# Decoder layer with expert routing: masks on VectorE, an earlier first load, router logits kept on chip

## The chip, the cores and the metric

One core of one Trainium2 chip. The metric is the device time of one execution in microseconds; the kernel before takes 2158.2 us (median of 3 runs, 2157.67 to 2158.58). Engines: PE is TensorE, DVE is VectorE, ACT is ScalarE, POOL is GpSimd, SP is SyncE, which here issues most of the transfers. Each engine runs its own instructions in order and waits on semaphores for the others.

## The reference

A decoder layer on x of 16 sequences (B) by 256 tokens (T) by 512 (D), all in fp32: causal self-attention with 16 heads of 32, a layer norm, attention to a context with a mask of valid positions, a layer norm, then 8 experts, of which each takes the 512 tokens with its highest routing probability, and a last layer norm.

```
x = layernorm(x + self_attention(x))            # self_attention returns out + x
x = layernorm(x + cross_attention(ctx, ctx, x, mask))
route_prob = softmax(x @ Ws + bs).T             # 8 experts x 4096 tokens
route_vals, routes = top_k(route_prob, 512)
h = gelu(x[routes] @ W1 + b1);  out = (h @ W2 + b2) * route_vals
x = layernorm(x + scatter_add(out))
```

Self-attention adds minus infinity above the diagonal before the softmax; cross-attention replaces energies by -1e20 where the mask is 0.

## The kernel before

**Two phases.** `attention_phase` handles one sequence after another, `expert_phase` the router and the experts; between them all engines meet. Nearly all products keep fp32 accuracy by splitting each factor into a high and a low fp32r part and adding three products (high-high, high-low, low-high). ScalarE or GpSimd makes the high part by a copy, VectorE or GpSimd the low part by a subtraction. Other products are plain fp32.

**Iterations and slots.** Every engine runs `steps(body)`: iterations i = -1 to 17, of which 3 to 13 are a hardware loop. One iteration has a self slot (`fill_first`) and a cross slot (`fill_second`), each with 16 places p, one per head. The self slot of iteration i does self-attention of sequence i, the cross slot cross-attention of sequence i-1. In place p TensorE issues the scores of head p+2 (`scores`), transposes the probabilities of head p (`transpose_probs`), then the filler: matmuls for other sequences' projections. At p = 0, 4, 8, 12 it also weighs the values of four heads (`weigh`, 32 output columns per head, so four column groups of the array), and at p = 2, 6, 10, 14 it transposes the spread sums. VectorE takes the row maximum of head p+1 (`row_max`), copies the transposed probabilities of head p-1, or ScalarE does, and has its own filler; ScalarE exponentiates head p (`exponentiate`). So a head passes TensorE, VectorE, ScalarE, TensorE, VectorE or ScalarE, TensorE.

**Filler banks.** Three PSUM banks take the filler's results in the order of `FILLS`; TensorE may begin a use when the bank's last use is emptied (`emptied`), and readers wait for `full`. The x2 transposes go to bank 0, the logits to bank 2; q0, k0 and wo0 use bank 0, q1 and wo1 bank 1, k1 bank 2.

**Mask.** In a self slot `scores` adds -1e30 above the diagonal by two more products, a bf16 identity by a bf16 causal tile of 128x128 (L415), and VectorE takes two plain reductions (L650, L651). Both score products (L411) are 256 columns wide, though of the first only 128 are read later. In a cross slot VectorE's `tensor_tensor_reduce` (L646) adds a mask to the PSUM tile, writes it back and takes the extreme in one go; the scores have the opposite sign there, so the exponential has scale -1.

**Stacking.** q and k of a sequence lie in SBUF by 128 rows of four heads. SyncE issues 32 transfers of 128 KB per kind and iteration (`stack`), which put the high and low parts of one head on top of each other; first q, when q1's bank is emptied, then k.

**Start.** SyncE loads wq and wk in halves into raw tiles, of which two are xln and x1; then wv, wo, wox, ws, lnwb, bo, bs, and 12 small blocks of the cross weights. ScalarE waits for all four halves, scales and copies, VectorE subtracts (L636). Only then (`wsplit` 4) x of sequence 0 is loaded into xln (L336). Before anything else TensorE waits for all weights, then `fuse_cross` multiplies cross weights together (L536 to L541), with ScalarE's copies between.

**Router.** TensorE takes the logits of a sequence in two instalments, at p = 2 and 3 of the cross slot, four fp32 products of 8 output columns by 256 tokens summed in PSUM (L529); ScalarE adds the bias (L884), SyncE stores them to DRAM. The expert phase loads them all, TensorE transposes them in 32 pieces of 8x128 (L1214), and VectorE starts on the softmax (L1320). A search of ten rounds follows on VectorE (L1339), which finds each expert's threshold, then slot numbers (L1369), then `vals`, five columns of bf16 for each token and expert (L1372 to L1378), and the pick of the rows (L1244), after which GpSimd gathers them (L1585). VectorE splits the first w1 and w2 groups (L1403, L1408) beside the gather.

## Time and profile before

| | us |
|---|---|
| median of 3 runs | 2158.2 |
| profiled execution | 2161.0 |
| span of the profile | 2159.3 |
| TensorE busy | 1964.4 (91%) |
| VectorE busy | 1305.1 (60%) |
| ScalarE busy | 1087.3 (50%) |
| GpSimd busy | 375.7 (17%) |

The span begins with the first instruction of any engine and ends with the last. The attention phase takes the first 1290 us, the router's own work the next 93, the experts the rest. Within the attention phase an iteration with all its parts takes about 74.1 us. Busy time is counted once where instructions of an engine overlap; the duration of a matmul includes its way through the array, so the distance of two starts says what one costs in a stream. The records of a plain fp32 product come in two, each with its own weight load; those of an fp32r or bf16 product in one.

### The profile page before, as it was taken

How to read it: one execution, taken by the hardware profiler on the slowest of the kernel's cores; microseconds unless marked ns; L12 is line 12 of the kernel's file. 1: busy time of each engine (PE TensorE's matmuls, PEld its weight loads, DVE VectorE, ACT ScalarE, POOL GpSimd, SP SyncE). 2: the span in 40 equal slices, each digit the busy share in tenths (PEclk: the TensorE clock that was granted, in tenths of full speed). 3: DMA queues.
4: the chain of work that ended last, by engine and by line, in shares of the span. 5: the costliest groups of instructions: out<-in, count | busy, mean ns of one | idle time of the engine just before them, and what ended most of it. 6: DMA issues, size and time to landing. Idle time of an engine off the chain costs nothing. (4 is left out here: it accounts for less than half of the span.)

```text
span 2159.3 us, 42272 instructions
## 1 busy us (share of the span) xinstructions
PE 1964.4 (91%) x13055; PEld 1471.9 (68%) x13055; DVE 1305.1 (60%) x3558; ACT 1087.3 (50%) x3081; POOL 375.7 (17%) x476
## 2 busy tenths in 40 slices
PE   4889999999999999999999871699999999999995
PEld 3656776776677667767766440487878788787884
DVE  1357677777777776777777647544453454445466
ACT  2455666566566656665665430234444343444441
POOL 1111212122212212121221200101011020101033
PEclk9899999999999999999999985699999999999998
DMA  5366556665756665566657411233241443324284
GB/s 161 98 165 147 145 151 148 162 160 138 168 137 159 151 160 142 151 146 164 159 128 159 119 64 65 78 117 103 98 132 68 139 129 128 102 97 122 77 278 175
DMA packets 103956, 291.10 MB, mean 135 GB/s; under 512 B 22088, under 2 KB 28616, under 8 KB 95304
## 3 DMA queue, kind: packets, MB, share of 16 engines
q1 hardware_dynamic: 96648, 272.32, 45.9%
q0 software_dynamic: 7232, 17.83, 3.1%
q8 instruction: 40, 0.66, 0.1%
q14 instruction: 36, 0.29, 0.0%
HBM read 122.16 MB, written 33.69 MB: 72 GB/s over the span
## 5 line engine op out<-in xcount | busy, mean ns | idle before, releaser
L810 ACT ACTIVATE pr<-head,nmax 128x256 f32<-128x256 f32 (+1 forms) x1024 | 450.1, 452 | 145.2 <-DVE nmax L651 105.2
L427 PE MATMUL head<-ident,pr 128*128 128x128 f32 x1792 | 286.6, 277 | 20.9 <-ACT pr L810 20.6
L1540 ACT ACTIVATE h<-h,b1t 128x512 f32<-128x512 f32 x128 | 88.0, 687 | 402.6 <-PE h L1287 402.6
L1427 DVE TENSOR_TENSOR h_lo<-h,h_hi 128x512 fp32r<-128x512 f32 x128 | 88.8, 694 | 330.7 <-ACT h_hi L1544 330.7
L659 DVE COPY pt<-head 128x512 f32<-128x512 f32 (+1 forms) x320 | 202.3, 632 | 111.5 <-PE outT L443 110.5
L646 DVE CUSTOM_DVE_ANT_0 head<-head,maskb 128x256 f32<-128x256 f32 x512 | 206.8, 446 | 68.5 <-PE head L411 67.7
L427 PEld LDWEIGHTS head<-ident,pr 128*128 128x128 f32 x1792 | 201.3, 141 | 35.1 <-ACT pr L810 33.1
L810 ACT ACTIVATION_READ_ACCUMULATOR pr<-head,nmax 128x1 f32 x1024 | 212.8, 208 | 0.0
L1257 PE MATMUL y<-w_hi,h_hi 128*128 128x512 f32 x512 | 205.6, 402 | 0.5
L411 PE MATMUL head<-ks_self,qs_self 128*128 128x256 f32 x512 | 173.9, 421 | 32.2 <-DMA ks_self<-kp_lo 21.0
L1287 PE MATMUL h<-fxt_hi,w_hi 128*128 128x512 f32 x512 | 200.7, 392 | 1.4 <-DVE fxt_lo L1416 1.4
L1287 PE MATMUL h<-fxt_lo,w_hi 128*128 128x512 f32 x512 | 200.0, 391 | 0.0
L1257 PE MATMUL y<-w_hi,h_lo 128*128 128x512 f32 x512 | 199.8, 390 | 0.0
L1287 PE MATMUL h<-fxt_hi,w_lo 128*128 128x512 f32 x512 | 199.7, 390 | 0.0
L1257 PE MATMUL y<-w_lo,h_hi 128*128 128x512 f32 x512 | 199.5, 390 | 0.0
L411 PEld LDWEIGHTS head<-ks_self,qs_self 128*128 128x128 f32 x512 | 90.0, 193 | 136.3 <-issue 79.9
L939 POOL COPY rspread<-rinv 128x256 f32<-128x256 f32 x128 | 50.9, 398 | 679.8 <-DVE rinv L663 679.8
L819 ACT COPY pt<-head 128x384 f32<-128x384 f32 (+1 forms) x192 | 99.5, 518 | 70.3 <-PE head L427 69.9
L509 PE MATMUL fill<-wv,xtf 128*128 128x512 f32 x256 | 132.4, 601 | 0.0
L466 PE MATMUL fill<-wox,ot_cross 128*128 128x512 f32 x256 | 128.1, 610 | 0.9 <-DVE ot_cross L669 0.9
L411 PE MATMUL head<-ks_cross,qs_cross 128*128 128x256 f32 x512 | 122.2, 321 | 6.2 <-DMA qs_cross<-xt_lo 6.2
L466 PE MATMUL fill<-wo,ot_self 128*128 128x512 f32 x256 | 125.2, 603 | 0.0
(224 smaller groups left out, 4093.2 us busy)
## 6 DMA issues: line engine op xcount, KB each, us to landing
w1raw<-in_w SPq DMA_DIRECT2D x32, 1024.0 KB, 5.2
w2raw<-in_w SPq DMA_DIRECT2D x32, 1024.0 KB, 4.9
qs_self<-qp_hi SPq DMA_DIRECT2D x128, 128.0 KB, 2.4
qs_self<-qp_lo SPq DMA_DIRECT2D x128, 128.0 KB, 2.4
ks_self<-kp_hi SPq DMA_DIRECT2D x128, 128.0 KB, 2.4
ks_self<-kp_lo SPq DMA_DIRECT2D x128, 128.0 KB, 2.4
ks_cross<-kp_hi SPq DMA_DIRECT2D x128, 128.0 KB, 2.4
ks_cross<-kp_lo SPq DMA_DIRECT2D x128, 128.0 KB, 2.4
```

The lines of the kernel that those rows point to most:

```text
L411: last = nc.tensor.matmul(s[:, t * T:(t + 1) * T], qs[kind][:, h % HG, h // HG, t * P:(t + 1) * P], ks[kind][:, h % HG, h // HG, :], start ...
L427: last = nc.tensor.transpose(hb[h % HG][:, col:col + P], pr[h % 2][:, t * T + k * P:t * T + (k + 1) * P], ident[:])
L466: last = nc.tensor.matmul(ps[:, :], ot[kind][:, c, t * P:(t + 1) * P], w[:, c, :], start=c == 0, stop=c == C - 1)
L509: last = nc.tensor.matmul(ps[:, :], xtf[:, c, t * P:(t + 1) * P], wv[:, c, :], start=c == 0, stop=c == C - 1)
L646: last = nc.vector.tensor_tensor_reduce(out=part, in0=part, in1=maskb[:, t, :], scale=1.0, scalar=TOP, op0=ALU.add, op1=ALU.min, accum_out ...
L659: nc.vector.tensor_copy(pt[h % HG][:, 0:w], hb[h % HG][:, 0:w]).then_inc(copied[False], 1)
L810: last = nc.scalar.activation(pr[h % 2][:, t * T:t * T + w], hb[h % HG][:, t * T:t * T + w], ACT.Exp, scale=-1.0 if kind == "cross" else 1 ...
L819: nc.scalar.copy(pt[h % HG][:, 0:w], hb[h % HG][:, 0:w]).then_inc(copied[True], 1)
L1257: last = nc.tensor.matmul(yp[s][:, :], hp[k][a][:, s * P:(s + 1) * P], w2[g % 2][x][:, m, :], start=f == 0 and n == 0, stop=f == FC - 1 an ...
L1287: last = nc.tensor.matmul(hps[k][:, :], w1[g % 2][a][:, c, m * P:(m + 1) * P], xt[x][:, c, :], start=c == 0 and n == 0, stop=c == C - 1 an ...
L1427: nc.vector.tensor_tensor(hp[f % 2][1][:], h[:, :], hp[f % 2][0][:].bitcast(F32), ALU.subtract).then_inc(h_split, 1)
L1540: nc.scalar.activation(h[:, :], hps[f % 2][:, :], ACT.Gelu_apprx_tanh, bias=b1t[:, e, f:f + 1]).then_inc(gelu, 1)
```

## The change

- **Masks.** The causal products and the identity tile in bf16 go. `causal` becomes 128x256 in bf16 (zeros, then the triangle with +1e30), wq is scaled by the negative factor, and `row_max` does for self heads what it did for cross heads, with 128 columns for the first half of the rows and 256 for the second. The first score product of a self head is now 128 columns wide. The exponential has scale -1 throughout.
- **Logits.** `ws` is padded with zeros to 32 columns per chunk, and the four chunks go to four column groups of one bank, not summed; `parted` takes them with the bias, two fp32 transposes (`turn_logits`, p = 6) bring tokens onto partitions, and VectorE sums the four parts into `lgt`, an SBUF tile that lives through both phases (`sum_logits`, p = 7). Store, reload and the 32 transposes go.
- **Places.** q1, k0 and k1 move one place ahead, as do wo0's products and the copies and subtractions that belong to them; wo1 has its two first parts at p = 13.
- **Start.** The raw tiles are others, so x of sequence 0 is loaded third, after wq; each half has its own semaphore; lnwb and wv come next. VectorE's four subtractions come after the scaling of x; TensorE waits for weights where it needs them. `fuse_cross` moves to iteration 0, cross slot, p = 13.
- **Expert phase.** GpSimd makes `iota`, `vals` and the first low parts of w1 and w2; VectorE keeps the rest.

```diff
-CAUSAL = -1.0e30
+CAUSAL = 1.0e30
...
-            for n, w in enumerate(("wq", "wk")):
-                for k in range(2):
-                    sp.dma_start(raws[2 * n + k], io[w][:, :, k * T:(k + 1) * T]).then_inc(ld_qk, 16)
-            sp.dma_start(wv[:], io["wv"]).then_inc(ld_w, 16)
+            for n in range(4):
+                w, k = ("wq", "wk")[n // 2], n % 2
+                sp.dma_start(raws[n], io[w][:, :, k * T:(k + 1) * T]).then_inc(ld_qk[n], 16)
+                if n == 1:
+                    sp.dma_start(xln[:, :, :], io["x"][0].rearrange("(t p) d -> p t d", p=P)).then_inc(ld_x, 16)
...
-            sp.wait_ge(wsplit, 4)
-            sp.dma_start(xln[:, :, :], io["x"][0].rearrange("(t p) d -> p t d", p=P)).then_inc(ld_x, 16)
...
-                    was_emptied(sp, i, "logit")
-                    sp.dma_start(d3, logits).then_inc(stored_logits, 16)
...
-            pe.wait_ge(consts_pool, 4)
-            pe.wait_ge(wsplit, 4)
-            pe.wait_ge(ld_w, 16 * (7 + 3 * HG))
+            pe.wait_ge(consts_pool, 5)
...
                 for t in range(TT):
-                    last = nc.tensor.matmul(s[:, t * T:(t + 1) * T], qs[kind][:, h % HG, h // HG, t * P:(t + 1) * P], ks[kind][:, h % HG, h // HG, :],
+                    w = P if kind == "self" and t == 0 else T
+                    last = nc.tensor.matmul(s[:, t * T:t * T + w], qs[kind][:, h % HG, h // HG, t * P:(t + 1) * P],
+                                            ks[kind][:, h % HG, h // HG, 0:w],
                                             start=t == 0, stop=True, skip_group_check=True)
-                if kind == "self":
-                    for t in range(TT):
-                        last = nc.tensor.matmul(s[:, t * (T + P):t * (T + P) + P], identb[:], causal[:],
-                                                start=False, stop=True, skip_group_check=True)
...
+            def router_logits(i):
+
+                ps, is_full = fill_bank(i, "logit")
+                for k in range(2):
+                    was_emptied(pe, i, f"x2t{k}")
+                for c in range(C):
+                    last = nc.tensor.matmul(ps[HD * c:HD * (c + 1), 0:T], ws[:, c, :], x2t[:, c, :], start=True, stop=True,
+                                            skip_group_check=True)
+                last.then_inc(is_full, 1)
+
+            def turn_logits(i):
+
+                was_emptied(pe, i, "logit")
+                ps, is_full = fill_bank(i, "lt")
+                for t in range(TT):
+                    last = nc.tensor.transpose(ps[:, t * P:(t + 1) * P], parted[:, t * P:(t + 1) * P], ident[:])
+                last.then_inc(is_full, 1)
...
+                if isinstance(i, int) and i == 0 and p == 13:
+                    fuse_cross()
+                    pe.wait_ge(fused_sb, 1 + C)
+                    pe.wait_ge(wsplit, 5)
...
+                for t in range(TT):
+                    w = P if kind == "self" and t == 0 else T
+                    blocked = maskb[:, t, :] if kind == "cross" else causal[:, T - w:T]
+                    part = hb[h % HG][:, t * T:t * T + w]
+                    last = nc.vector.tensor_tensor_reduce(out=part, in0=part, in1=blocked, scale=1.0, scalar=TOP,
+                                                          op0=ALU.add, op1=ALU.min, accum_out=nmax[:, h, t:t + 1])
...
+            def sum_logits(i):
+
+                filled(dve, i, "lt")
+                nc.vector.tensor_reduce(lgt[:, i - 2, :, :],
+                                        bank("lt")[:, 0:T].rearrange("p (t c m) -> p t m c", t=TT, c=C)[:, :, 0:E, :],
+                                        AX.X, ALU.add).then_inc(frees("lt"), 1)
...
+                if p == 8 and isinstance(i, int) and i == FIRST:
+                    for n in range(4):
+                        low_weights(n)
...
+            pool.wait_ge(prob_done, 1)
+            nc.gpsimd.tensor_copy(vals[:, :, :, 2], prob[:, :, :]).then_inc(vals_done, 1)
...
+            pool.wait_ge(w1_high, 1)
+            nc.gpsimd.tensor_tensor(w1[0][1][:], w1raw[0][:], w1[0][0][:].bitcast(F32), ALU.subtract).then_inc(w1_split, 1)
+            pool.wait_ge(w2_high, 1)
+            nc.gpsimd.tensor_tensor(w2[0][1][:], w2raw[0][:], w2[0][0][:].bitcast(F32), ALU.subtract).then_inc(w2_split, 1)
```

## Rows read from the trace of the kernel before

**Rows 1.** Windows: start:end, length, busy (records) PE, PEld, DVE, ACT, POOL, PEclk, DMA, GB/s.
```profile
562.00:594.00 32.00, 30.75 (x228) 20.13 (x227) 23.71 (x63) 19.90 (x72) 6.66 (x13) 1.00 0.64 152
594.00:636.00 42.00, 41.76 (x323) 31.96 (x322) 30.16 (x103) 27.16 (x96) 8.92 (x10) 1.00 0.59 153
...
1283.00:1356.00 73.00, 12.21 (x66) 7.30 (x66) 48.98 (x266) 5.70 (x7) 2.30 (x9) 0.53 0.21 78
```
**Rows 2.** Timeline of TensorE, self slot: start, duration, engine, line, output<-inputs, count, [idle before <-releaser].
```profile
570.56 0.50 PE L411 MATMUL head<-ks_self,qs_self 128*128 128x256 f32 x2 [0.74 <-DVE pt L659]
...
573.02 0.29 PE L415 MATMUL head<-causal,identb 128*128 128x128 bf16 x2
573.14 0.50 PE L427 MATMUL head<-ident,pr 128*128 128x128 f32 x3
...
577.29 0.55 PE L427 MATMUL head<-ident,pr 128*128 128x128 f32 x3 [0.22 <-ACT pr L810]
```
**Rows 3.** Timeline of VectorE, a self head and a cross head.
```profile
577.06 0.28 DVE L650 TENSOR_REDUCE nmax<-head 128x1 f32<-128x128 f32 x1
577.26 0.41 DVE L651 TENSOR_REDUCE nmax<-head 128x1 f32<-128x256 f32 x1
577.59 0.41 DVE L669 TENSOR_TENSOR ot_self<-outT,rsb 128x256 f32<-128x256 f32 x1
...
594.39 0.42 DVE L646 CUSTOM_DVE_ANT_0 head<-head,maskb 128x256 f32<-128x256 f32 x1
...
595.11 0.41 DVE L669 TENSOR_TENSOR ot_self<-outT,rsb 128x256 f32<-128x256 f32 x1
```
**Rows 4.** Groups by form: line, engine, operation, xcount, busy us, mean ns, idle before.
```profile
L509 PE MATMUL fill<-wv,xtf 128*128 128x512 f32 x256 | 132.4, 601 | 0.0
...
L996 POOL TENSOR_TENSOR xt_lo<-ctxt,xt_hi 128x1024 fp32r<-128x1024 f32 x16 | 37.7, 2354 | 2.0
...
L541 PE MATMUL head<-wox,x 128*128 128x512 f32 x6 | 4.6, 905 | 0.0
```
**Rows 5.** Timeline of TensorE, cross slot.
```profile
601.94 1.03 PE L529 MATMUL fill<-qp_hi,ws 128*8 128x256 f32 x4
...
607.72 1.07 PE L443 MATMUL outT<-pt,v_cross 128*32 128x256 f32 x16
...
611.16 0.38 PE L452 MATMUL outT<-ident,rspread 128*128 128x128 f32 x2
```
**Rows 6.** Timeline of all engines, the first 36 us.
```profile
10.37 1.06 ACT L786 ACTIVATE xln<-xln 128x1024 f32<-128x1024 f32 x1 [8.29 <-DMA x<-in_wk]
...
22.03 0.69 DVE L672 BATCH_NORM_STATS2 stats_y<-xln 128x6 f32<-128x512 f32 x1 [3.97 <-DMA xln<-in_x]
...
24.95 1.00 DVE L679 TENSOR_SCALAR xln<-xln,mv_y,rstd_y 128x512 f32<-128x512 f32 x2 [1.21 <-POOL rstd_y L933]
...
29.51 0.60 PE L474 MATMUL fill<-ident,xln 128*128 128x128 f32 x4
...
35.59 0.36 PE L497 MATMUL fill<-xt_hi,wq_hi 128*128 128x256 f32 x1
```
**Rows 7.** Timeline of TensorE, end of iteration 0.
```profile
114.54 0.80 PE L411 MATMUL head<-ks_self,qs_self 128*128 128x256 f32 x2 [6.16 <-DMA ks_self<-kp_lo]
```
**Rows 8.** Timeline of all engines, between the phases.
```profile
1284.53 3.50 PE L529 MATMUL fill<-qp_hi,ws 128*8 128x256 f32 x8 [0.33 <-ACT qp_hi L833]
...
1298.10 0.42 DVE L1320 TENSOR_REDUCE rmax<-tp 128x32 f32<-128x256 f32 x1 [7.15 <-PE tp L1214]
```
**Rows 9.** Timeline of all engines, end of the router.
```profile
1351.18 0.23 DVE L1372 CAST vals<-tile_id 128x32 bf16<-128x32 int32 x1
...
1355.42 0.42 DVE L1381 COPY slott<-tp 128x256 f32<-128x256 f32 x1
...
1365.69 2.99 POOL L1585 DMA_INDIRECT xin<-x_rows,nidx  x1 [72.69 <-DVE nrv L1395]
```
**Rows 10.** Timeline of VectorE beside a GpSimd subtraction.
```profile
591.61 2.33 DVE L679 TENSOR_SCALAR x<-x,mv_x,rstd_x 128x512 f32<-128x512 f32 x2
```

More of the change, by code:

```diff
@@ L224, in attention_phase @@
         fp = [ctx.enter_context(nc.psum_tensor(f"fill{k}", [P, 512], F32)) for k in range(3)]
-        ld_qk = sem("ld_qk")
+        ld_qk = [sem(f"ld_qk{n}") for n in range(4)]
+        ld_ln = sem("ld_ln")
+        ld_wv = sem("ld_wv")
         ld_w = sem("ld_w")
@@ L277, in attention_phase @@
         raws = [t[:, :, :].rearrange("p t d -> p (t d)").rearrange("p (c n) -> p c n", c=C)
-                for t in (xln, x1, x1res, x2)]
+                for t in (v["cross"], x1res)] + [ot[k][:, :, :] for k in ("self", "cross")]
+        bdraw = x2[:, 1, 0:3 * P].rearrange("p (n e) -> p n e", n=3)
         bdturn = x2[:, 0, 0:3 * P].rearrange("p (n e) -> p n e", n=3)
@@ L632, in _, with low_weights @@
             nc.vector.memset(half[:], -0.5).then_inc(consts_dve, 1)
-            for n in range(4):
+            def low_weights(n):
                 dve.wait_ge(wsplit_hi, n + 1)
@@ L639, in row_max @@
             def row_max(i, kind, h):
-                s = hb[h % HG]
-                if kind == "cross":
-                    hold(dve, scored, heads_before(i, kind) + h + 1)
-                    for t in range(TT):
-                        part = s[:, t * T:(t + 1) * T]
-                        last = nc.vector.tensor_tensor_reduce(out=part, in0=part, in1=maskb[:, t, :], scale=1.0, scalar=TOP,
-                                                              op0=ALU.add, op1=ALU.min, accum_out=nmax[:, h, t:t + 1])
-                else:
-                    dve.wait_ge(scored, heads_before(i, kind) + h + 1)
-                    nc.vector.tensor_reduce(nmax[:, h, 0:1], s[:, 0:P], AX.X, ALU.max, negate=True)
-                    last = nc.vector.tensor_reduce(nmax[:, h, 1:2], s[:, T:2 * T], AX.X, ALU.max, negate=True)
+                if kind == "self" and h == 0 and isinstance(i, int) and i == 0:
+                    dve.wait_ge(consts_pool, 5)
+                hold(dve, scored, heads_before(i, kind) + h + 1)
+                for t in range(TT):
[4 more added lines that the diff above has]
+                                                          op0=ALU.add, op1=ALU.min, accum_out=nmax[:, h, t:t + 1])
                 last.then_inc(maxed, 1)
@@ L1210, in _ @@
         def _(pe):
-            pe.wait_ge(consts, 3)
-            pe.wait_ge(ld_logits, 16)
-            for n in range(NT):
-                last = nc.tensor.transpose(tp[:, n * E:(n + 1) * E], lg[:, n * P:(n + 1) * P], idn[0:E, 0:E])
-            last.then_inc(lg_t, 1)
+            pe.wait_ge(consts, 2)
             pe.wait_ge(ld_b1, 16)
```

180 lines of the change are left out of this document (87 added, 93 removed).

## The prediction

> **What bounds the kernel now.** I read the windows first, then TensorE's timeline, then the waits. In a steady iteration (74.1 us; self slot 32 us, cross slot 42 us) TensorE has work for 30.75 of 32 us and 41.76 of 42 us, VectorE for 23.71 and 30.16 [rows 1]. So TensorE's instruction stream sets the pace of the attention phase, and a step taken off it is worth its own start-to-start time, unless TensorE then waits. It waits in two places of a self slot, 0.74 us for VectorE's copy and 0.22 us for ScalarE's exponential [rows 2]: short chains over the other engines which don't shrink when TensorE does. The ramp before the first scores, the router between the phases and the ends of both are chains of latency, where nothing runs beside the work shown. The expert phase after the first gather is TensorE at full rate and the change leaves it alone.
>
> **1. Causal mask off TensorE.** Each of the 256 self heads loses two bf16 products of 128 columns. The pair holds TensorE from 573.02 to 573.14, 0.12 us [rows 2]; 16 heads make 1.92 us of an iteration. Two stretches are latency chains: from the first of them (spreading of sums, ScalarE copies, VectorE, then the copy that TensorE awaits for 0.74 us) one or two pairs are given back, and the same before the 0.22 us wait. I give back 0.45 us and keep 1.47 us, over 15 iterations 22 us. The first iteration, partly paced by transfers, gives 1 us. Together 23 us; bounds 15 (half given back) and 31 (256 x 0.12).
>
> **2. The mask on VectorE.** A self head's two row maxima go from 577.06 to 577.59, 0.53 us; a cross head's two masked ones go from 594.39 to 595.11, 0.72 us, for 2 x 256 columns [rows 3]. The new self pair is 128 + 256 columns. At VectorE's slope between the two old reductions (0.20 and 0.33 us apart) a narrow one saves 0.13 us, so 0.59 us: 0.06 us more per head, 1 us more per self slot, where VectorE has 8 us without work [rows 1]. It lies beside TensorE's work except in the two chains, where it is in the 0.45 us above. If that cover were gone, it would cost 256 x 0.06 = 15 us.
>
> **3. Score products of 128 columns.** With the mask gone, the first of a head's two fp32r products shrinks from 256 to 128 columns. No fp32r product under 256 columns is in the trace. Below: it follows the columns, 0.05 us less per head, 13 us in all. Above: it runs at the pace of plain fp32, whose 512-column product is two records of 0.43 us pitch each (601 ns busy) [rows 4], 1.67 ns per column: 0.21 us against 0.12 us for the 256-column fp32r product, 0.10 us more per head, 25 us in all. I take zero, since the weight load ahead of each product stays as long as it is and would sit in the place of the columns saved.
>
> **4. Router logits.** Now two instalments per iteration, four records of 128x8 weights, 1.03 us each; the weighing of values runs four column groups at once, 16 records in 1.07 us, two products per group; a pair of fp32 transposes takes 0.38 us [rows 5]. New: one product per group, half of 1.07 us, plus one pair of transposes: 2.06 - 0.53 - 0.38 = 1.15 us less. Thirteen full iterations, and two near the end at half value as TensorE waits there: 14 x 1.15 = 16 us. If the groups did not run together, the four products would cost 2.06 us as now and the transposes would make it 5 us slower; the 16 records in 1.07 us speak against that. The sum on VectorE is one reduction of 64 outputs, at most the 0.28 us of a 128-column one, behind a wait that stands one slot after the transposes; queued behind it is the row maximum of head 9, which TensorE needs a slot later. The Trainium skill, TensorEngine Tiling (Array Packing), Key Properties, says a change of tiling mode drains the array; this would add a gain for one instalment fewer, which the sum does not count.
>
> **5. Projections one place earlier.** The same matmuls, so no TensorE time. The k0 fill now begins in place 5, one place after VectorE empties q0's bank, in place of two; ScalarE and VectorE are in order there and done before their exponential of head 5, so I see no new wait. SyncE's stacking of q and k starts 2 us earlier and loses its wait on the logits. Zero; 0 to +0.4 us per iteration if the bank is late.
>
> **6. The start.** x is issued behind the weight splits now, and VectorE starts on it at 22.03; it is scaled by 25.95, its transposes begin on TensorE at 29.51, after the fusing of the cross weights, and the q projection at 35.59 [rows 6]. Four 512 KB loads are in by 10.37, where ScalarE starts [rows 6]. As the third of five in the queue x should be in a load's time (about 1.5 us) sooner, at 8.9. Statistics, root and scaling took 3.9 us from 22.03; so transposes at 12.9, and the 6.1 us from 29.51 to 35.59 give 19.0. TensorE then is not warmed by the fusing: fp32 records of 512 columns took 905 ns there against 601 ns later [rows 4]; I add 2 us: 21.0 in place of 35.6, that is 14.6 us. Bounds 10 (the values' weights late, the slow clock all the way) and 17. VectorE's four low parts of 1024 columns (at 1.04 ns per column about 1.1 us each) come after the scaling of x and end near 17.5, still before the projections.
>
> **7. Fusing in iteration 0.** It moves to place 13 of the second slot, before scores which today wait 6.16 us for the stacked keys, at 114.54 [rows 7]. Fusing takes some 8 us (its eight wide records of 905 ns fill most of it), ahead of it go eight records of output projection, 3.4 us at 0.43 us pitch [rows 4], behind it the rest. TensorE would come to the first scores about 2 us late, but with its projections done, and the stacks of the later heads arrive one group after another anyway. Zero; -2 to +4.
>
> **8. Between the phases.** The old tail is 3.50 us of logit products from 1284.53, then a copy, a store, a reload and 32 transposes, until the first maximum at 1298.10; the granted clock averages 0.53 there, mostly the low level [rows 1, 8]. New: products about 1285.0 to 1286.0 (four groups at once), copy 0.5, transposes 0.7, sum 0.3 (estimates from the like operations [rows 3, 5], the transposes at the low clock): 1287.6. The phase can end then, if the stores of x2 are in, which are issued before the logit products. VectorE sets its constants (some 0.8 us) and reduces at 1288.6: 9.5 us; bounds 6 and 10.
>
> **9. Router preparation on GpSimd.** VectorE's list from 1351.18 to the copy at 1355.42 leaves; the transposes it then waits for need some 0.75 us from 1351.3 (a pair at the low clock): 3.4 us less. VectorE also drops two weight splits beside the first gather, which took 2.99 us of GpSimd's time [rows 9], later ones under 1 us: 0 to 2.7 us, I take 1.5. Against it: GpSimd now does two subtractions of 2048 columns, by the 2354 ns of its 1024-column one [rows 4] about 4.4 us each, while VectorE runs its search; two VectorE scalings took 2.33 us, not 1.0, beside such a GpSimd subtraction [rows 10]. The search has small VectorE operations in every 4.4 us round, so each of the two can hold it once: +3 us, bounds 0 and +9. The Trainium skill, SBUF — State Buffer, Who interferes with whom, says the two engines share a port pair under an exclusive lock, and that a VectorE tensor_tensor with both inputs in SBUF contends with GpSimd's reads. By that the small additions of the search would be held; the scaling row agrees for its kind.
>
> **Sum.** -23 - 16 - 14.6 - 9.5 - 3.4 - 1.5 + 3 = -65.0 us. The profiled execution took 2161.0 us (span 2159.3), 2.8 us above the median of 2158.2; on the median the forecast is 2093.2 us.
>
> **Rivals.** (a) The 128-column fp32r product runs at the fp32 pace: +25 us, 2118. For it: nothing in the trace shows it cheap, and the old kernel computes 128 unused columns. Against it: none shows it dear. (b) TensorE's shrinkage turns into waits: half of parts 1 and 4 come back as longer waits on VectorE's copy, +20 us, 2113. For it the two existing waits [rows 2]; against it VectorE's and ScalarE's free quarter. (c) Slower: the masked maxima are paid on TensorE's path in every head. If the operation and its read-out don't overlap on a PSUM tile of a self head, a pair costs 1.17 us, 0.64 us more; 256 of them, all on the path, are 164 us, against gains of 65: 2257. It decides from 65 / 256 = 0.25 us per head. Against it: cross slots run the same operation and TensorE waits little there. (d) The starting gain is lost, as the fuse in iteration 0 gives it back: 2106.
>
> **How the numbers follow.** Forecast 0.55, its own range 2078 to 2104; (a) 0.24; (b) 0.09; (d) 0.06; (c) 0.02; more gain than bounded 0.04. The low end is the forecast less 13 (part 3), 3 (contention), 3 (start) and 2 (others), about 2072; the high end is (a) with the start's lower bound, 2122. A difference of 0.2% (4 us) is what a measurement of this kernel can tell. All cases but (c) and a sliver lie below: faster 0.97, same 0.01, slower 0.02.
>
> **What would show it.** Steady iterations of 71.5 us (74.1 - 1.47 - 1.15); no causal product, the 128-column score product about 0.12 us apart from its neighbour, 0.21 us under (a); four logit records overlapped in some 0.55 us; TensorE's waits in the self slot no more than 0.5 us longer; q projection near 21, first scores about 14 us sooner; first maximum of the router some 9.5 us sooner after the last x2 scaling; search rounds of 4.4 us but for one or two longer ones. I am wrong if iterations stay above 73 us or the ramp gains under 8 us.

## The result and the profile after

The kernel after takes 2123.3 us (median of 4 runs, 2121.5 to 2125.6) against 2157.9 for the one before in the same runs: ratio 0.9839, 95% interval 0.9827 to 0.9851. The forecast was 2093.2 with a range from 2072 to 2122, so the change brought 36 of the 65 us forecast, and the time lies just above the range. The profiled spans are 2122.9 and 2159.3 us. Cut at events that both traces have:

| stretch | before | after | difference | forecast |
|---|---|---|---|---|
| first instruction to the q projection | 35.6 | 21.7 | -13.9 | -14.6 |
| to the first kx product (end of iteration 0) | 86.9 | 82.2 | -4.7 | -1 |
| 15 iterations, kx to kx | 1093.3 | 1079.2 | -14.1 | -37 |
| to the last scaling of x2 | 67.3 | 66.9 | -0.3 | -1 |
| to the router's first maximum | 15.0 | 6.4 | -8.6 | -9.5 |
| to the first counting pass | 4.7 | 7.1 | +2.4 | 0 |
| to the last counting pass | 41.9 | 50.0 | +8.1 | +3 |
| to slott | 10.7 | 7.3 | -3.4 | -3.4 |
| to the first expert product | 27.9 | 23.9 | -4.0 | -1.5 |
| experts | 775.9 | 778.2 | +2.3 | 0 |

(kx: a head of the cross keys' projection, the first filler of a self slot.) The ramp and the phases' border came out near the forecast; the iterations gave a little over a third of theirs, and the search lost more. (The experts' 2.3 us don't belong to the change: with it, other kernels below take 774.1 to 776.8 us for them.)

A whole steady iteration as a window (columns as in [rows 1]); the two windows there add up to 74 us with 72.51 us of TensorE's work:

```profile
538.30:611.60 73.30, 70.37 (x521) 50.66 (x519) 53.63 (x197) 47.09 (x167) 15.59 (x22) 1.00 0.64 154
```

The iteration shrank by 0.85 us, not by 2.6, though TensorE's busy time fell by 2.1 us. What grew is its waits. For the same iteration (waits of TensorE: what it waited for, us in total, times, longest), first before, with 1.4 us, then after, with 2.8 us:

```profile
PE head L427 <- ACT pr L810: 0.7, 3, 0.3
PE head L411 <- DVE pt L659: 0.7, 1, 0.7
...
PE head L420 <- ACT pr L827: 1.3, 4, 0.4
PE head L407 <- DVE pt L665: 0.8, 1, 0.8
PE fill L526 <- ACT qp_hi L850: 0.5, 1, 0.5
PE outT L436 <- DVE pt L665: 0.2, 1, 0.2
```

TensorE's timeline of the same iteration, a self head and the logits, answering to [rows 2, 5]:

```profile
539.44 1.07 PE L436 MATMUL outT<-pt,v_cross 128*32 128x256 f32 x16 [0.23 <-DVE pt L665]
540.44 0.50 PE L407 MATMUL head<-ks_self,qs_self 128*128 128x128 f32 x2
540.77 0.49 PE L420 MATMUL head<-ident,pr 128*128 128x128 f32 x3
...
547.45 0.50 PE L407 MATMUL head<-ks_self,qs_self 128*128 128x128 f32 x2 [0.80 <-DVE pt L665]
...
578.67 0.64 PE L526 MATMUL fill<-qp_hi,ws 128*32 128x256 f32 x8 [0.51 <-ACT qp_hi L850]
579.24 0.38 PE L492 MATMUL fill<-xt_hi,wq_hi 128*128 128x256 f32 x1
```

The pair of score products hands over after 0.33 us, with no causal pair behind it (before: 0.46 with it). The eight logit records hold TensorE for 0.57 us, the length forecast, but a new wait of 0.51 us stands ahead of them. The self slot's wait for VectorE's copy is nearly that of before (0.80 against 0.74). So TensorE's own savings are there, and still the iteration is long. A part of the answer is on VectorE, whose timeline at the turn of the iteration is this:

```profile
535.08 0.68 DVE L665 COPY pt<-head 128x512 f32<-128x512 f32 x1
538.00 0.30 DVE L656 CUSTOM_DVE_ANT_0 head<-head,causal 128x128 f32<-128x128 f32 x1 [2.24 <-issue]
538.22 0.14 DVE L656 DVE_READ_ACCUMULATOR2_ANT nmax<- 128x1 f32 x1
538.22 0.47 DVE L656 CUSTOM_DVE_ANT_0 head<-head,causal 128x256 f32<-128x256 f32 x1
538.60 0.14 DVE L656 DVE_READ_ACCUMULATOR2_ANT nmax<- 128x1 f32 x1
538.60 0.69 DVE L665 COPY pt<-head 128x512 f32<-128x512 f32 x1
```

The masked pair takes 0.60 us, as forecast (0.59). Before it VectorE sits idle for 2.24 us, and nothing that another engine did ends it. The sequencers' own instructions of the loop's line in that window show where the time is (name, count, duration, first and last start):

```profile
L287 DVEq COMPARE_BRANCH  x1: 63/63/63, 534.8 to 534.8; - x1
...
L287 DVEq FUSED_REGOPS  x1: 63/63/63, 537.8 to 537.8; - x1
```

From VectorE's loop branch to its next instruction 3.0 us pass. In the kernel before it is 0.29 us (559.0 behind 558.7), and no engine takes over 0.35 us at a turn of the loop:

```profile
L287 DVEq COMPARE_BRANCH  x1: 56/56/56, 558.7 to 558.7; - x1
L287 DVEq FUSED_REGOPS  x1: 63/63/63, 559.0 to 559.0; - x1
```

The DMA queues of the window 380 to 750 us (five turns) in the kernel after have a second queue (packets, MB, share):

```profile
q1 hardware_dynamic: 23186, 56.99, 63.8%
q14 instruction: 26, 0.21, 0.2%
```

In the kernel before, the same window shows `q1` alone: nothing is fetched in the loop. Here some five packets of code are fetched at each turn, one of them between 534 and 538.5 us, where the gap is. That VectorE waits for code is the reading which the experiments below test.

The start and the border, answering to [rows 6, 8, 9]:

```profile
9.45 0.69 DVE L678 BATCH_NORM_STATS2 stats_y<-xln 128x6 f32<-128x512 f32 x1 [8.51 <-DMA xln<-in_x]
...
12.36 1.00 DVE L685 TENSOR_SCALAR xln<-xln,mv_y,rstd_y 128x512 f32<-128x512 f32 x2 [1.21 <-POOL rstd_y L951]
...
21.67 0.38 PE L492 MATMUL fill<-xt_hi,wq_hi 128*128 128x256 f32 x1
...
1331.10 1.22 POOL L1608 DMA_INDIRECT xin<-x_rows,nidx  x1 [56.96 <-DVE nrv L1401]
```

And the router, timeline of all engines, where VectorE meets GpSimd (compare [rows 10]):

```profile
1259.08 2.82 DVE L1340 COPY probr<-prob 128x128 f32<-128x128 f32 x2
1259.46 0.93 POOL L1587 CAST vals<-tile_id 128x256 bf16<-128x256 int32 x1
...
1265.19 4.50 POOL L1602 TENSOR_TENSOR w_lo<-w1raw,w_hi 128x2048 fp32r<-128x2048 f32 x1
1265.51 0.48 DVE L1352 TENSOR_SCALAR_CACHE_REDUCE hits<-probt,cand 128x256 bf16<-128x256 f32 x1
...
1266.31 3.41 DVE L1355 TENSOR_SCALAR step<-step 128x7 int32<-128x7 int32 x1
...
1269.65 4.50 POOL L1604 TENSOR_TENSOR w_lo<-w2raw,w_hi 128x2048 fp32r<-128x2048 f32 x1
...
1269.83 4.33 DVE L1360 TENSOR_TENSOR digit<-kept,unit 128x1 int32<-128x1 f32 x1
```

Two VectorE steps of 0.17 us last until the GpSimd subtraction beside them ends, 3.4 and 4.3 us, and the round takes 11.66 us in place of 4.41. The counting passes between (0.48 us) aren't held at all.

### The profile page after: what moved, and what is told of

The parts are those of the page before. It is cut to its first block and busy times, and to the rows that moved or that the text cites. A ratio compares the mean times of both kernels' runs of the same rounds, so it can differ in the third digit from the quotient of the medians.

```text
span 2122.9 us, 41930 instructions
## 1 busy us (share of the span) xinstructions
PE 1918.6 (90%) x12543; PEld 1442.6 (68%) x12543; DVE 1312.7 (62%) x4062; ACT 1089.6 (51%) x3081; POOL 391.2 (18%) x486
## 5 line engine op out<-in xcount | busy, mean ns | idle before, releaser
L656 DVE CUSTOM_DVE_ANT_0 head<-head,causal 128x128 f32<-128x128 f32 (+1 forms) x512 | 173.5, 379 | 49.4 <-PE head L407 25.8
L407 PE MATMUL head<-ks_self,qs_self 128*128 128x128 f32 (+1 forms) x512 | 167.9, 410 | 27.8 <-DMA ks_self<-kp_lo 15.7
L656 DVE DVE_READ_ACCUMULATOR2_ANT nmax<- 128x1 f32 x1024 | 145.2, 142 | 1.3
L407 PE MATMUL head<-ks_cross,qs_cross 128*128 128x256 f32 x512 | 129.5, 335 | 7.5 <-DMA qs_cross<-xt_lo 7.4
```

Source lines behind the costliest of these rows:

```text
L407: last = nc.tensor.matmul(s[:, t * T:t * T + w], qs[kind][:, h % HG, h // HG, t * P:(t + 1) * P], ks[kind][:, h % HG, h // HG, 0:w], start ...
L656: last = nc.vector.tensor_tensor_reduce(out=part, in0=part, in1=blocked, scale=1.0, scalar=TOP, op0=ALU.add, op1=ALU.min, accum_out=nmax[: ...
```

## The experiments

All times are medians, and an iteration is the mean of iterations 4 to 13, the ten that begin behind a turn of the loop. Where an expectation counts VectorE's loop body as 230, 250, 262 and 265 instructions, repeated clears and scalings were folded into one; unfolded it is 234 (before), 254, 266 (both b_pad32 and b_mask) and 269 (after). These counts, and the places in the program worked out from them, leave out the waits on semaphores that are instructions of their own. With them an iteration has 270 records of VectorE in the trace of before, 302 in b_pad32's, 318 in b_mask's and 321 in the kernel after's.

**b_mask: the masks alone** (the part of the diff in `scores`, `row_max`, `causal`, the signs; on the kernel before).

> The kernel before with its masks moved alone: the causal matmul pair gone from TensorE, VectorE adds the causal tile and takes the maximum in one pass, first query tile's product 128 columns wide. Everything else as before. Theory of the prediction (TensorE's stream paces, 0.09 us kept per head): the iteration falls from 74.15 to about 72.7 us, the total from 2158 to 2133 to 2139 us. Rival (the 0.12 us per head comes back as waits, for VectorE's longer maximum and ScalarE's exp behind it): iteration 73.4 to 73.8 us, total 2146 to 2152 us, and TensorE's idle time in the self slot grows from about 1 us to about 2 us.

2155.8 us, ratio 0.9985 (0.9976 to 0.9995); iteration 74.26 us, if anything longer. Both theories were wrong about the size. Place by place (from one head's transposes to the next head's) TensorE gains 0.06 to 0.14 us in most of the self slot, and loses 1.23 us in one, the second after the loop's turn:

```profile
555.09 0.30 DVE L645 CUSTOM_DVE_ANT_0 head<-head,causal 128x128 f32<-128x128 f32 x1 [3.28 <-PE head L411]
```

```profile
556.51 1.07 PE L440 MATMUL outT<-pt,v_cross 128*32 128x256 f32 x16 [1.32 <-DVE pt L654]
```

VectorE's first maximum behind the branch is late, its copy behind that too, and TensorE waits 1.32 us for the copy. VectorE's branch costs 3.1 us here as well. (The profile names TensorE as what the maximum waited for; the scores it needs had started at 550.97, so the branch is the cause.)

**a_full: the width of the first score product.**

```diff
-                    w = P if kind == "self" and t == 0 else T
+                    w = T
```

> The kernel after with one width changed: the self slot's first score product is 256 columns wide again (128 in the kernel after); maximum and exp still read 128. If a product of 128 columns costs TensorE what one of 256 does, nothing moves: iteration 73.3 us, total within 2 us of 2123. If the narrow one runs at its width, the pair of score products takes 0.06 us more in each of 256 heads, up to 15 us in all: 2130 to 2138 us. If the narrow one is at the slow pace of fp32 (rival of the prediction), the full one is faster: 2100 to 2110 us.

2123.5 us, iteration 73.43. The pair of score products takes 0.34 or 0.35 us with the wide one and 0.33 with the narrow one, and the total doesn't move: rival (a) falls, and part 3's zero stands.

**a_lows: GpSimd's two subtractions back on VectorE**, behind the first expert's indices (`low_w1(0, 0)`, `low_w2(0, 0)` in, GpSimd's two out).

> The kernel after with the low parts of the first two weight tiles subtracted on VectorE behind the first expert's indices again, as in the kernel before; GpSimd no longer makes its two subtractions of 2048 columns beside the search. Theory of contention: the first search round falls from 11.7 to about 4.5 us, the first gather grows again from 1.2 to about 3 us and the second from 0.95 to 1.6 us, so the total is 2123 less 7.2 plus 2.5, about 2118 us. Rival (the first round is long for another reason, such as the first pass over its code): the round stays near 11.7 us and the total is 2124 to 2127 us.

2122.5 us. The first round is 4.54 us, so the subtractions were its 7.1 us; but from the row indices (`nidx`) to the first product 18.5 us pass in place of 14.4 (first gather 2.99 again). So 4.1 of the 7.1 us are lost again in the gather. The 3 us that should be left don't show in the total, which is 0.8 us lower with intervals that overlap.

**a_places: the projections at their old places** (the part of the diff in `fill_second` for q1, k0, k1, wo0, wo1 undone on the three engines).

> The kernel after with the cross slot's projections back at the places of the kernel before (second query projection at heads 4 to 6, key projections at 6 to 8 and 9 and 10, output projection from 11), on TensorE, VectorE and ScalarE alike; router logits stay as in the kernel after. If the moved places are what ate the gain of the cross slot (steps of 3.3 us where the stream before had 2.6), the iteration falls from 73.3 to 72.3 to 72.8 us and the total to 2107 to 2115 us. If they are free (the prediction's 0), total within 2 us of 2123. If they were moved for a reason (a bank or a copy comes late otherwise), the total rises by 3 to 8 us.

2126.8 us (0.9858, 0.9842 to 0.9874, which overlaps the 0.9839 of the kernel after), iteration 73.72 against 73.30: no gain, and the iteration is longer, for the reason of b_mask. The places that were changed take 0.8 us less, but the place behind the turn is 1.1 us longer, since with the earlier places TensorE came to that place later and waited only 0.23 us for the late VectorE. The moved places covered the branch. Two effects of opposite sign had to be parted.

**b_pad20 and b_pad32: a longer VectorE loop body without masked maxima.**

```diff
                     filler(i, p)
+                    if not isinstance(i, int) and (H if kind == "cross" else 0) + p < 32:
+                        nc.vector.memset(spare[:, n:n + 1], 0.0)
```

The one below 32 is 20 in b_pad20.

> The kernel before (masks still on TensorE) with 20 clears of a spare column (128x1) added to VectorE's loop body, one behind each of the first 20 heads of an iteration: the body grows from 230 to 250 instructions, its work by 20 x 0.06 = 1.2 us per iteration, which VectorE's idle time holds. Theory (in the kernel after and in the one with the masks alone, VectorE's first maximum behind the loop's turn starts 2 to 3 us late because the body, 265 and 262 instructions, has outgrown what is kept of the code): at 250 nothing is late yet, iteration 74.1 to 74.3 us. Rival (each added instruction costs, or the masked maxima themselves make the turn slow): the gap at the turn is proportional, near 1.5 us, or not there with either padding.

> As the padding by 20, with 32 clears: the body has 262 instructions, as many as the kernel with the masks alone, but no masked maximum in the self slot. Theory (size of VectorE's loop body decides): VectorE sits idle for about 3 us behind the loop's turn, TensorE waits about 1.2 to 1.5 us for it, iteration 75.3 to 75.7 us against 74.15, total up by 12 to 17 us. Rival (the masked maxima decide, not the count): no gap, iteration 74.1 to 74.4 us. If the place of the body in the program decides and not its size, either padding can show the gap or none.

2161.0 and 2158.2 us (one run each), iterations 74.33 and 74.32, branch 0.28 us in both. 266 instructions cost nothing here and 3 us in b_mask. Against the theory of size this speaks only by that count; with the waits b_mask has 16 more (318 against 302), and what settles it is b_pad32_shift and a_shift below.

**a_unroll and b_mask_unroll: the loop written out.**

```diff
-LOOP = (3, B - 2)
+LOOP = (B - 2, B - 2)
...
-            with eng.Fori(*LOOP) as i:
-                body(i)
```

> The kernel after with the eleven looped iterations written out: no turn of a loop, waits against constants, the same order of work. Theory of the loop's turn: VectorE's gap of 2 us at each turn goes, iterations 72.7 us as the one behind the loop in the kernel after has, total 2123 less 11 x 0.6, about 2116 us. Rival (the gap is no matter of the loop): iterations stay at 73.3 us, total 2121 to 2126 us. If a straight program costs more in fetching code than the loop did, the total is above 2126 us.

> The kernel before with its masks moved alone, and the looped iterations written out. If the mask's removal is worth what the prediction took (1.47 us per iteration) and the loop's turn ate it, iterations are 72.7 to 73.0 us and the total is 2155.8 less 11 x 1.4, about 2140 us. If it never was worth that, iterations stay at 73.9 to 74.3 us and the total at 2150 to 2158 us.

2118.3 us (0.9806) and 2142.3 us (0.9919, 0.9901 to 0.9937). Undisturbed iterations take 72.71 us with the whole change (five of the ten) and 72.50 with the masks alone (two of the ten). The others are up to 1.6 us longer, so the mean of the ten is 73.10 and 73.24 us. The masks alone are worth 16.5 us in total once the loop is gone, where they were worth 3.2 in it. In the one long iteration of a_unroll that I followed, TensorE waits 1.25 us for the stacked keys behind one slow issue of SyncE (1.53 in place of 0.59 us).

**b_pad32_shift: the same body at another place of the program** (98 clears more in the written-out iterations 0 to 2).

> The kernel before (masks on TensorE) with VectorE's loop body padded by 32 clears as before, and 98 more clears spread over iterations 0 to 2 ahead of the loop: VectorE's loop now lies at instructions 495 to 761 of its program, where the kernel with the masks alone has it (397 to 663 without the 98). Theory (the place of the loop in VectorE's code decides whether its start is still at hand at the branch): the instruction behind the loop's branch comes 3 us after it instead of 0.29 us, and the iteration grows from 74.3 to 75.3 us or more. Rival (the masked maxima in the body decide): 0.3 us behind the branch, iteration 74.3 us.

2165.7 us (one run), iteration 75.02, branch 3.0 to 3.3 us at each turn, and the instruction queue is there:

```profile
q14 instruction: 25, 0.20, 0.2%
```

Not a single instruction of the loop differs from b_pad32, and it has no masked maximum in a self slot. The place of the loop in VectorE's code decides.

**a_shift, a_places_shift, a_serial_shift: the branch's cost taken away** (158 clears ahead of the loop in each).

```diff
+                    for _ in range(2):
+                        if isinstance(i, int) and 0 <= i < LOOP[0] and moved[0] < 158:
+                            nc.vector.memset(spare[:, moved[0]:moved[0] + 1], 0.0)
+                            moved[0] += 1
                     filler(i, p)
```

> The kernel after with 158 clears of a spare column (128x1) spread over VectorE's iterations 0 to 2, ahead of the loop, nothing else: its loop lies at instructions 654 to 923 instead of 496 to 765. The three iterations may grow by 0 to 3 us in all. Theory of place: the branch costs 0.3 instead of 3.0 us, loop iterations fall from 73.3 to 72.7 us, total 2123 less 7 plus up to 3, about 2117 us. Rival (masked maxima, or a body over some size): the branch still costs 3 us and the total is 2123 to 2127 us.

2115.0 us, ratio 0.9806 (0.978 to 0.9832), iteration 72.88:

```profile
L289 DVEq COMPARE_BRANCH  x1: 56/56/56, 534.2 to 534.2; - x1
L289 DVEq FUSED_REGOPS  x1: 63/63/63, 534.6 to 534.6; - x1
```

The body has 321 records, as many as in the kernel after, and at this place its turn costs nothing extra: size alone doesn't decide. 158 useless instructions make the kernel 8 us faster by the medians; the intervals of the two ratios still overlap, and of these 8 us the ten iterations carry 4.2. The search gains 1.0 us too: its rounds take 4.38 in place of 4.49 us.

> As the shifted kernel after, and the cross slot's projections at the places of the kernel before. The branch's 3 us hid what the places cost: without them this kernel should have the iteration of its written-out one, 72.4 us or less, against 72.7 with the places of the kernel after: total 3 to 8 us below the shifted kernel after. If the places cost nothing, the two are within 2 us of each other.

2109.5 us, ratio 0.9768 (0.9752 to 0.9785), iteration 72.11. With the branch out of the way the moved places cost 0.77 us per iteration, and with the old places the branch costs 1.6 us (73.72 against 72.11), not 0.4. TensorE's timeline of a_shift shows where the places lose:

```profile
596.52 0.60 PE L422 MATMUL head<-ident,pr 128*128 128x128 f32 x4
596.96 1.02 PE L461 MATMUL fill<-wo,ot_self 128*128 128x512 f32 x2
597.42 0.80 PE L409 MATMUL head<-ks_cross,qs_cross 128*128 128x256 f32 x2
598.56 0.66 PE L422 MATMUL head<-ident,pr 128*128 128x128 f32 x4 [0.34 <-ACT pr L833]
599.05 1.88 PE L461 MATMUL fill<-wo,ot_self 128*128 128x512 f32 x4
600.37 0.80 PE L409 MATMUL head<-ks_cross,qs_cross 128*128 128x256 f32 x2
601.01 0.60 PE L422 MATMUL head<-ident,pr 128*128 128x128 f32 x4
```

The new places cut the output projection into six pieces, the old ones into five, and two places now hold a single chunk of it and no other filler. The first of them, from 596.52 to 598.56, takes 2.04 us, though its work is worth 1.54: 0.44 for four transposes, 0.86 for two records at a pitch of 0.43, 0.24 for the pair of score products. TensorE comes early for the probabilities and ScalarE's exponential isn't ready. This is 0.50 of the 0.77 us. The other, from 606.35 to 607.90, takes 1.55 us and waits for nothing, so being short isn't enough by itself. Another 0.13 us goes in a third short place, from 589.38 to 590.91, where six projection records take 1.52 us in place of the 1.39 us that six take in a_places_shift. The trace names no wait there.

The cut itself is free. It looks as if the pair of score products behind the wide plain fp32 records cost 0.64 us (600.37 to 601.01) and not 0.24, but its recorded start lies 0.03 us behind that of the last wide record, so 0.40 of that record's 0.43 us are in the 0.64. From 599.05 to 601.01 there are 1.96 us, which is four records of 0.43 and a pair of 0.24.

The third, with the router products in one column group:

```diff
-  matmul(ps[HD * c:HD * (c + 1), 0:T], ws[:, c, :], x2t[:, c, :], start=True, stop=True, ...)
+  matmul(ps[0:HD, 0:T], ws[:, c, :], x2t[:, c, :], start=c == 0, stop=c == C - 1)
```

> As the shifted kernel after, with the four router products in one column group (accumulated in rows 0 to 31 of the bank, the same eight passes) instead of four groups side by side; the other rows of the copied tile stay zero. If the column groups run side by side and the path through them matters (the prediction: 1.1 us per iteration), iterations grow from 72.7 to 73.5 to 73.9 us. If the time is lost again in waits of the cross slot anyway, they stay within 0.3 us of 72.7.

2138.7 us (one run), iteration 74.10. The eight records take 1.84 us in one group, from 586.68 to the next product at 588.52, against 0.57, and the column groups are worth 1.22 us per iteration.

**a_quiet: GpSimd's router work in the counting stretches** (the semaphore `chain` rises by 6 in each round).

```diff
+            pool.wait_ge(chain, 6)
             nc.gpsimd.tensor_copy(iota[:, :], iota32[:, :]).then_inc(consts, 1)
...
-            nc.gpsimd.tensor_tensor(w1[0][1][:], w1raw[0][:], ..., ALU.subtract).then_inc(w1_split, 1)
+                for half_ in range(2):
+                    pool.wait_ge(chain, 6 * n_r)
+                    n_r += 1
+                    cs = slice(2 * half_, 2 * half_ + 2)
+                    last = nc.gpsimd.tensor_tensor(w[0][1][:, cs, :], raw[0][:, cs, :], ..., ALU.subtract)
```

> The kernel after with GpSimd's router work moved in time only: its casts of the constants and of the probabilities wait for the search to begin, and its two subtractions of 2048 columns are cut into four of 1024, one in the counting stretch of each of rounds 4 to 7. Theory (a VectorE clear, copy or integer step waits while GpSimd works, a counting pass of the search does not): the pair of copies ahead of the search takes 0.45 instead of 2.8 us, all rounds take 4.4 to 4.6 us, the gathers keep 1.2 and 0.95 us; total 2123 less 7.2 less 2.4, about 2113 us. Rival (GpSimd slows any VectorE work beside it): rounds 4 to 7 grow by 1 to 2 us each and 4 to 8 us of it are lost again.

2115.7 us (one run). Ahead of the search 4.7 us (7.1), all rounds 4.48 to 4.54, gathers 1.22 and 0.95. Four subtractions lie beside counting passes, and nobody waits:

```profile
1279.32 2.35 POOL L1612 TENSOR_TENSOR w_lo<-w1raw,w_hi 128x1024 fp32r<-128x1024 f32 x1 [2.79 <-DVE cand L1349]
```

**a_xlate: x loaded last again** (its load behind wox and `wsplit_hi` 4).

> The kernel after with its first x loaded last again: behind the output weights, and after the high parts of the q and k weights. If the early load is what brought the first projection from 35.6 to 21.7 us, the projection starts at 33 to 37 us and the total is 2135 to 2139 us. If the split of the weights behind x and the moved fuse carried it, the projection starts before 30 us.

2132.4 us (one run), first projection at 32.5 us. The early load is 10.9 of the ramp's 13.9 us. The other 3 should be TensorE no longer fusing first, and the moved splits; no run takes these apart.

**a_places3_shift: the logits one head later.**

> The shifted kernel after with the projections at the places of the kernel before, and the eight router products one head later (head 3 instead of 2). At head 2 TensorE waits 0.51 us for ScalarE's copy of the second half of x2's columns. If that wait is what the logits give back, it goes and the iteration falls from 72.11 to 71.6 to 71.9 us. If the products only meet another full place, it stays within 0.1 us of 72.11 or rises.

2108.4 us (one run), iteration 72.22. The wait of 0.51 us at the logits goes, and at the same head one of 0.48 us for ScalarE's exponential appears: the place is short now, and ends on the longest chain of the two.

**b_shift: which edge of the loop counts** (98 clears ahead, body of before).

> The kernel before with the 98 clears ahead of the loop alone: VectorE's loop keeps its 234 instructions and lies at 495 to 729. The loops that paid 3 us began at 495 or 496 and ended at 761 or 765; those that paid 0.3 us lay at 397 to 631, 397 to 663 and 654 to 923. If it is the start that is too early for what is still held (start at 495), the branch costs 3 us here too. If it is the end (761 and later) that passes into a further block of code while the start is still in an earlier one, it costs 0.3 us here and the instruction queue moves nothing during the loop.

2159.1 us (one run), iteration 74.31, branch 0.29 us. From the same start the longer loop pays and the shorter one doesn't: 495 to 729 costs nothing, 495 to 761 costs 3 us. The end alone isn't it either, as a_shift's loop ends at 923 and pays nothing.

**best1 and best0: the parts together**, with the fuse in iteration -1 (best1) or where the kernel after has it (best0).

> The kernel after with four edits: VectorE's loop shifted by 158 instructions (branch 0.3 instead of 3 us), projections at the places of the kernel before, GpSimd's router work in the counting stretches, and the fuse of the cross weights at the end of iteration -1, where TensorE waits 10.5 us for the stacked keys, instead of in iteration 0. Sum from the single runs: 2109.5 (shift and places) less 9.5 (GpSimd) less 3 to 7 (iteration 0 without the fuse, 68 instead of 61 to 65 us), so 2093 to 2098 us. If the fuse delays the first scores by what it saves, 2099 to 2101 us.

> The kernel after with three edits: VectorE's loop shifted by 158 instructions, projections at the places of the kernel before, GpSimd's router work in the counting stretches of the search. The fuse stays in iteration 0 as in the kernel after. Against the version with the fuse in iteration -1 (2098.3 us): iteration 0 loses the wait of 6.3 us for the stacked keys that came back there, and gains the fuse's own 5 to 6 us, so 0 to 4 us less, 2094 to 2098 us. If the early fuse was free, 2098 to 2101 us.

2098.3 us (ratio 0.9719, 0.9702 to 0.9735) and 2098.3 us (0.9723, 0.9705 to 0.974). Both beat the kernel after by 25 us, and the two can't be told apart. From the first scores to the first kx product best1 takes 63.8 us, with a wait of 6.3 us for the stacked keys, and best0 59.9. An iteration of best0 as a window:

```profile
534.60:606.70 72.10, 69.74 (x526) 50.56 (x522) 55.38 (x198) 47.16 (x168) 15.61 (x22) 1.00 0.63 156
```

## Why the prediction was wrong

The mechanism of the forecast, TensorE's stream sets the pace and a step taken off it is worth its time, held for the masks, the start and the border between the phases. Four steps failed: the masked maxima taken as free on VectorE (part 2), the moved places at zero (part 5), the contention at +3 us (part 9), and the logits' full size (part 4). The runs that undo the first three one after another go from 2123.3 to 2115.0 (a_shift), 2109.5 (a_places_shift) and 2098.3 us (best0), that is 25 of the 30 us missed. The first two of these sizes are less sure than the sum, since the intervals of neighbours overlap there. By its own sign, iterations above 73 us (73.30), the prediction failed too.

Per iteration the way from before to after is 74.15, less 1.35 (masks: from the scores of one self slot's head 0 to those of the cross slot's head 0, before against a_places_shift), less 0.69 (logits: the rest down to 72.11 in a_places_shift), plus 0.77 (places, to 72.88 in a_shift), plus 0.42 (branch, to 73.30). With 2.47 us forecast, 2.04 are there once places and branch are out of the way.

1. **Masks off TensorE, -1.47 forecast.** 1.35 us in the loop, and 1.65 in the two undisturbed written-out iterations of b_mask_unroll, which have lost the loop as well. The step was right.
2. **Masks on VectorE, 0 forecast: failed.** I priced the operation (0.06 us more per head, measured 0.07) and called it hidden, and it is. I didn't count its instructions. Each masked maximum is an operation and a read-out, so a pair takes four instructions where two reductions took two: 32 more in the loop. Some 100 more stand ahead of it, which moves the loop from 397-631 to 496-765. There its branch fetches code, and in b_mask that ate nearly the whole gain of part 1 (3 us of 23 left). In the kernel after it costs 0.4 us per iteration, as the moved places cover the rest.
   That the place of the loop decides is shown by b_pad32 against b_pad32_shift, and by a_shift. Which places are bad is not. The Trainium skill, Runtime: NRT & Kernel Launch, Instruction fetch mechanics, says that code is held as a first-in-first-out store of two blocks of 256 instructions, and that a taken branch to a target outside them has to fetch. By that a body that touches three blocks would pay at each turn, and one that touches two wouldn't. The runs allow this without testing it: 397-631, 397-651, 397-663, 495-729 and 654-923 pay nothing, 495-761 and 496-765 pay 3 us, which fits if 7 to 15 uncounted instructions stand ahead. With the waits counted, as the traces have them (453-722, 453-742, 452-753, 551-820 and 710-1030 free, 550-851, 552-869 and 552-872 paying), it fits only if 173 to 203 do. Both are estimates from the page's block size, and where the blocks begin was not measured.
3. **128-column product, 0.** Right; a_full.
4. **Logits, -1.15 forecast.** The mechanism held: 0.57 us for the products (0.53 forecast), 1.22 us lost without the groups. The term was too large by 0.46: at head 2 all eight products now stand where half of them stood, and TensorE waits 0.51 us there for ScalarE's copy of the second half, a wait that the sum put at nothing (place 2.74 us long, 2.54 before). The place at head 3 loses 1.15 us, and the transposes make another 0.2 us longer. The cross slot keeps 0.7 us.
5. **Places, 0 forecast, +0.77 measured: failed.** The matmuls are the same and cost the same. What "I see no new wait" left out is the length of a place: the first one with a single chunk of wo ends 0.50 us late, on ScalarE's exponential, and another short one 0.13 us late. I looked for a late bank, and none is late.
6. **Start, -14.6 forecast, -13.9 measured**, the q projection at 21.67 (21.0 forecast).
7. **Fuse, 0.** The stretch to the first kx gave 4.7 us, 1 of them forecast; the wait of [rows 7] is 1.1 us now. How much is the fuse's stays open: this stretch varies by up to 3.7 us among kernels with the fuse at the same place (82.2 us here, 85.8 in a_quiet), along with the granted clock behind the long wait for the first keys (0.80 in the window 44 to 60 us here, 0.56 in a_quiet's, level 1.2 GHz for most of it).
8. **Between the phases, -9.5 forecast, -8.6 measured.**
9. **GpSimd.** slott -3.4 as forecast; gather -4.0, beyond the bound of 2.7: 2.4 us in issuing the first two transfers, and 1.6 us from the last of them to the first expert product. **Contention: failed**, +3 forecast, +9.5 measured (7.1 in the first round, 2.4 in the copies ahead of it, which the sum didn't have). 1 us more is the place of the search's code, as a_shift's rounds of 4.38 us show. I took each subtraction to hold one small step briefly, by [rows 10]'s 1.3 us; a held step waits for all that is left of the GpSimd instruction. The Trainium skill, SBUF — State Buffer, Who interferes with whom, says that the one that comes second blocks fully, and excepts a tensor_scalar that writes out its accumulator. The trace agrees on both: 3.41 and 4.33 us, and the counting passes at 0.48.

The rivals: (a) fell in the trace and by a_full; (b), half of the gain coming back as longer waits, came near in size, with 1.4 us more of waits per iteration against its 1.3, but only 0.3 of it is for VectorE's copy; 0.6 is for ScalarE's exponential and 0.5 for its copy at the logits. (c) didn't happen; (d) neither.

## What to carry to other kernels

Count the instructions that a change adds to a loop, not only their time: look at each engine's loop branch and at whether an instruction queue moves data during the loop, and try the loop at another place of the code before judging a change that seems to bring nothing. Put GpSimd's SBUF work beside VectorE instructions that it doesn't hold, in pieces shorter than that stretch. When filler is moved between places, look at each place that becomes short: where it is shorter than the chain over the other engines that ends it, TensorE waits, and what the place would have held makes another one longer. A recorded start of a matmul isn't the moment at which its own price begins, so add up a whole place before a product is called dear.

## What the runs showed of the hardware

- A turn of the loop on VectorE, from the branch to its next instruction, takes 0.28 to 0.37 us, or 2.9 to 3.6 us with some five packets of code fetched, by the loop's place alone (b_pad32 against b_pad32_shift).
- An fp32r product of 128 columns costs TensorE what one of 256 does, within 0.02 us (0.33 us for the pair against 0.34 or 0.35 in a_full).
- A pair of fp32r products of 256 columns costs 0.24 us also behind plain fp32 records of 512 columns; its recorded start lies inside the last record's 0.43 us (a_shift, 599.05 to 601.01).
- Router logits: four column groups of 32 columns side by side take 0.57 us, one after another in one group 1.84 us.
- VectorE copies and small steps wait out a GpSimd cast or subtraction (0.45 us became 2.82, 0.17 became 4.33); its passes with an accumulator don't (0.48 us beside a subtraction of 4.50 us).
